# New keys of two heads handled together in a paged attention loop

### Which function is being tuned?

```python
        q = _rmsnorm(q, q_norm_w)
        k = _rmsnorm(k, k_norm_w)
...
        q = _rope(q, pos)
        k = _rope(k, pos)
        L = NPP * PSIZE
        kc = k_cache[block_table].reshape(bsz, L, HK, D)
        vc = v_cache[block_table].reshape(bsz, L, HK, D)
        k_all = jnp.concatenate([kc, k], axis=1)
        v_all = jnp.concatenate([vc, v], axis=1)
...
        scores = jnp.einsum('bqhd,bkhd->bhqk', q, k_all) * SCALE
        scores = jnp.where(valid[:, None, None, :], scores, -1e+30)
        probs = jax.nn.softmax(scores, axis=-1)
        o = jnp.einsum('bhqk,bkhd->bqhd', probs, v_all)
        o = o.reshape(bsz, seqlen, HQ * D)
        return jnp.einsum('bse,de->bsd', o, Wo)
```

### Which lines change?

Scores of the new keys are made with the queries as weights (128 columns) and the 32 keys moving, straight into query-major layout, so the turning round goes. The ring of score tiles has four places instead of three, laid out so that the 32 new-key columns of an even and an odd head stand side by side: one transpose handles both and gives 64 rows. ScalarE copies these 64 rows once per pair. The new V rows of odd heads are put on the 32 partitions beside those of even heads by 16 small DMAs on the SP queue, after the projection; batches alternate between the lower and the upper 64 partitions. Each head's new keys are then weighed by a matmul over 32 rows, the two heads on different row groups and output banks. The buffer for turned cached probabilities falls from two banks to one, and the output of four heads is copied out in two halves from two banks.

The diff (context mostly left out):

```diff
...
-NH = HK // GH
+SM_RING = 4
+HALF = P // 2
...
-    vn = m.new_v[:].rearrange("p (t n) -> p t n", t=NT)
+    new_v = m.new_v[:].rearrange("p (b n d) -> p b n d", b=B // 2, n=HK // 2)
+    vn = m.keys[:, 4096:4096 + 4 * L].rearrange("p (t n) -> p t n", t=NT)
...
-    new_rows = sb("new_rows", [P, NH * P])[:]
...
-    sm = sb("sm", [P, 3, KEYS + S])
-    mx = sb("mx", [P, 3])
-    nm = sb("nm", [P, 3])
+    sm = sb("sm", [P, SM_RING // 2, 2 * (KEYS + S)])
+    mx = sb("mx", [P, SM_RING])
+    nm = sb("nm", [P, SM_RING])
...
-    ptn = sb("ptn", [P, 2, TB, P])
+    ptn = sb("ptn", [P, 2, P])
...
-    pS, pT, pO = [bank[i] for i in (0, 1)], [bank[i] for i in (2, 3)], [bank[i] for i in (4, 5)]
-    pK = bank[6][:, HK * S:HK * S + NH * P]
-    pF, pN = bank[6][:, 0:HK * S].rearrange("p (g s) -> p g s", s=S), bank[7][0:S, 0:P]
+    pS, pT, pO = [bank[i] for i in (0, 1)], bank[2], [[bank[3], bank[4]], [bank[5], bank[6]]]
+    pF, pN = bank[7][:, 0:HK * S].rearrange("p (g s) -> p g s", s=S), bank[7][0:HALF, HK * S:HK * S + P]
...
-    pW, pM = [bank[i] for i in (6, 0)], [bank[i] for i in (3, 2)]
+    pW, pM = [bank[i] for i in (0, 1)], [bank[i] for i in (2, 3)]
...
-    new_scored, new_left = sem("new_scored"), sem("new_left")
-    new_turned, new_out, mask_ready, scored, maxed, nm_ready, probs_ready = (sem(n) for n in (
+    new_scored, new_turned, ptn_ready, new_weighed, new_v_in = (sem(n) for n in (
+        "new_scored", "new_turned", "ptn_ready", "new_weighed", "new_v_in"))
+    new_out, mask_ready, scored, maxed, nm_ready, probs_ready = (sem(n) for n in (
...
+    def probs(i):
+        at = (KEYS + 2 * S) * (i % 2)
+        return sm[:, i % SM_RING // 2, at:at + KEYS]
+    def new_probs(i):
+        at = KEYS + S * (i % 2)
+        return sm[:, i % SM_RING // 2, at:at + S]
+    def all_probs(i):
+        n = KEYS + S
+        return sm[:, i % SM_RING // 2, n * (i % 2):n * (i % 2 + 1)]
+    def rows_of_pair(p):
+        return HALF * (p // (HK // 2) % 2)
...
     def released(u):
...
+        for t in range(NT):
+            sp.wait_ge(v_ready, N_KC * (t + 1))
+            for j in range(TB):
+                for r in range(2):
+                    at = HALF * (j % 2) + S * r
+                    sp.dma_start(new_v[at:at + S, TB // 2 * t + j // 2],
+                                 vn[S * j:S * (j + 1), t].rearrange("p (n k d) -> p n k d", k=2, d=D)[:, :, r]
+                                 ).then_inc(new_v_in, 16)
...
-        pool.memset(ptn[:], 0.0).then_inc(cleared, 1)
...
-        pool.wait_ge(cleared, 2)
+        pool.wait_ge(cleared, 1)
...
+        pool.wait_ge(new_v_in, 16 * 2 * TB * NT)
         stage_k(1)
...
+                pe.wait_ge(ptn_ready, HK // 2 * (b - 1) + NEW_AT // 2)
...
-                last = pe.matmul(pK[S * (g % GH):S * (g % GH + 1), P * (g // GH):P * (g // GH + 1)],
-                                 kt[:, g, S * b:S * (b + 1)], q_of(b, g), start=True, stop=True)
+                last = pe.matmul(pF[:, g], q_of(b, g), kt[:, g, S * b:S * (b + 1)], start=True, stop=True)
...
-        def turn_new(b):
-            pe.wait_ge(new_left, b + 1)
-            for n in range(NH):
-                last = pe.transpose(pF[:, GH * n:GH * (n + 1)].rearrange("p g s -> p (g s)"),
-                                    new_rows[:, P * n:P * (n + 1)], m.ident[:])
-            last.then_inc(new_turned, 1)
...
         def scores(i):
...
-                pe.transpose(pT[i % 2][:, P * c:P * (c + 1)], sm[:, i % 3, P * c:P * (c + 1)], m.ident[:])
-            pe.transpose(pN, sm[:, i % 3, KEYS:], m.ident[:]).then_inc(p_turned, 1)
+                last = pe.transpose(pT[:, P * c:P * (c + 1)], probs(i)[:, P * c:P * (c + 1)], m.ident[:])
+            last.then_inc(p_turned, 1)
+        def turn_new(p):
+            i = 2 * p
+            pe.wait_ge(scaled, i + 2)
+            pe.wait_ge(new_out, min(i // HK + 1 + ((i + 1) % HK > NEW_AT), B))
+            if p:
+                pe.wait_ge(ptn_ready, p)
+            pe.transpose(pN, sm[:, p % (SM_RING // 2), KEYS:KEYS + 2 * S], m.ident[:]).then_inc(new_turned, 1)
+        def out_of(i):
+            return pO[i // GH % 2][i % 2][:, P * (i // 2 % 2):P * (i // 2 % 2 + 1)]
...
         def weigh(i):
...
-            out = pO[half % 2][:, P * (g % GH):P * (g % GH + 1)]
...
-                pe.wait_ge(ot_ready, half - 1)
+                pe.wait_ge(ot_ready, 2 * (half - 1))
...
-                pe.matmul(out, vg[:, b % 2, c, D * g:D * (g + 1)], pt[:, j, P * c:P * (c + 1)],
-                          start=(c == 0), stop=False)
-            pe.matmul(out, vn[:, b // TB, D * g:D * (g + 1)], ptn[:, j, b % TB], start=False,
-                      stop=True).then_inc(pv_done, 1)
+                last = pe.matmul(out_of(i), vg[:, b % 2, c, D * g:D * (g + 1)], pt[:, j, P * c:P * (c + 1)],
+                                 start=(c == 0), stop=False)
+            last.then_inc(pv_done, 1)
+        def weigh_new(p):
+            if p == 0:
+                pe.wait_ge(new_v_in, 16 * 2 * TB * NT)
+            pe.wait_ge(ptn_ready, p + 1)
+            for r in range(2):
+                b, g = divmod(2 * p + r, HK)
+                at = rows_of_pair(p) + S * r
+                pe.matmul(out_of(2 * p + r), new_v[at:at + S, b // 2, g // 2], ptn[at:at + S, p % 2], start=False,
+                          stop=True).then_inc(new_weighed, 1)
...
         def project_out(t):
-            pe.wait_ge(ot_ready, STEPS // GH // NT * (t + 1))
-            if t == 0:
-                pe.wait_ge(new_out, B)
-            else:
-                pe.wait_ge(maxed, STEPS)
+            pe.wait_ge(ot_ready, 2 * STEPS // GH // NT * (t + 1))
+            pe.wait_ge(maxed, STEPS - 1 + t)
...
-                turn_new(0)
         for i in range(STEPS):
             if i + 2 < STEPS:
                 scores(i + 2)
+            if i % HK == NEW_AT and i // HK + 1 < B:
+                new_scores(i // HK + 1)
...
                 project_out(0)
             turn_probs(i)
+            if i % 2:
+                turn_new(i // 2)
             if i:
                 weigh(i - 1)
-            if i % HK == NEW_AT and i // HK + 1 < B:
-                new_scores(i // HK + 1)
-            if i % HK == NEW_AT + 2 and i // HK + 1 < B:
-                turn_new(i // HK + 1)
+            if i and i % 2 == 0:
+                weigh_new(i // 2 - 1)
         weigh(STEPS - 1)
+        weigh_new(STEPS // 2 - 1)
...
-            act.activation(sm[:, i % 3], sm[:, i % 3], ACT.Exp, bias=nm[:, i % 3:i % 3 + 1], scale=SCALE,
+            j = i % SM_RING
+            act.activation(all_probs(i), all_probs(i), ACT.Exp, bias=nm[:, j:j + 1], scale=SCALE,
...
         def leave_probs(i):
-            b, j = i // HK % TB, i % 2
...
-            act.activation(pt[:, j], pT[j][:], ACT.Copy)
-            act.activation(ptn[S * b:S * (b + 1), j, b], pN, ACT.Copy).then_inc(pt_ready, 1)
-        act.wait_ge(cleared, 2)
+            act.activation(pt[:, i % 2], pT[:], ACT.Copy).then_inc(pt_ready, 1)
+        def leave_new(p):
+            at = rows_of_pair(p)
+            act.wait_ge(new_turned, p + 1)
+            if p >= 2:
+                act.wait_ge(new_weighed, 2 * (p - 1))
+            act.activation(ptn[at:at + HALF, p % 2], pN, ACT.Copy).then_inc(ptn_ready, 1)
...
-        def leave_new(b):
-            act.wait_ge(new_scored, b + 1)
-            if b:
-                act.wait_ge(new_turned, b)
-            act.activation(new_rows, pK, ACT.Copy).then_inc(new_left, 1)
-        leave_new(0)
...
         for i in range(STEPS):
...
             leave_probs(i)
-            if i % HK == NEW_AT + 1 and i // HK + 1 < B:
-                leave_new(i // HK + 1)
+            if i % 2:
+                leave_new(i // 2)
...
     def vector(dve):
         def rotate(r):
...
         def keep_v(u):
...
+            dve.wait_ge(normed, min(u, NR + 1) - 1)
...
         def start_batch(b):
...
-            dve.wait_ge(new_turned, b + 1)
+            dve.wait_ge(new_scored, b + 1)
...
         def maxes(i):
...
-            j = i % 3
+            j = i % SM_RING
...
-            if i >= 3:
-                dve.wait_ge(p_turned, i - 2)
-            dve.tensor_tensor_reduce(out=sm[:, j, 0:KEYS], in0=pS[i % 2][:], in1=mask[:, b % 2], scale=1.0,
+            if i >= SM_RING:
+                dve.wait_ge(new_turned, (i - SM_RING) // 2 + 1)
+            dve.tensor_tensor_reduce(out=probs(i), in0=pS[i % 2][:], in1=mask[:, b % 2], scale=1.0,
...
-            dve.tensor_copy(sm[:, j, KEYS:], fr[:, b % 2, g])
+            dve.tensor_copy(new_probs(i), fr[:, b % 2, g])
...
         def scale(i):
-            j, d = i % 3, i % 4
+            d = i % 4
...
-            dve.tensor_scalar(sm[:, j], sm[:, j], rden[:, d:d + 1], None, ALU.mult).then_inc(scaled, 1)
+            dve.tensor_scalar(all_probs(i), all_probs(i), rden[:, d:d + 1], None, ALU.mult).then_inc(scaled, 1)
...
         def leave_out(half):
...
-            dve.wait_ge(pv_done, GH * (half + 1))
```

(15 more changed lines are left out.)

### What does the profiler show before the change?

The page is one execution under the profiler, slowest core; times in us unless marked ns, Lnnn a source line. Parts: engine busy times, 40 slices in busy tenths (PEclk is TensorE's granted clock), DMA queues, the critical chain, the costliest instruction groups (busy, mean ns, idle before and its releaser), DMA issues.

```text
span 406.0 us, 6066 instructions; the slowest of 8 cores (394.8 to 406.0 us)
## 1 busy us (share of the span) xinstructions
PE 358.1 (88%) x2020; PEld 240.5 (59%) x2020; DVE 198.3 (49%) x584; ACT 185.2 (46%) x543; POOL 146.7 (36%) x263
## 2 busy tenths in 40 slices
PE   0125399999999999999999999999999789999996
PEld 0124264444444444476777777777877577777773
DVE  4952332445455451657676767676767624002001
ACT  3002021276988886445756666556766624000000
POOL 4877000266656535276363544536270000000000
PEclk9999999999999999999999999999999969999999
DMA  7967978999955405042606050413249960000000
GB/s 178 267 106 151 159 214 250 311 304 320 326 182 205 174 2 169 40 121 88 204 6 197 13 171 38 136 74 117 91 134 310 319 275 2 0 0 27 0 0 26
DMA packets 22144, 57.90 MB, mean 143 GB/s; under 512 B 2433, under 2 KB 11458, under 8 KB 19554
## 3 DMA queue, kind: packets, MB, share of 16 engines
q1 hardware_dynamic: 15890, 36.99, 31.4%
q0 software_dynamic: 5600, 19.43, 14.6%
q10 hardware_dynamic: 624, 1.10, 1.0%
HBM read 56.91 MB, written 0.61 MB: 142 GB/s over the span
## 4 chain that ended last, share of the span: by engine, by line
PE 44%; DMA 6%; POOL 2%; issue 1%; POOLq 1%; DVE 0%
PE bank L869 14%; PE bank L855 10%; PE bank L831 9%; DMA wqkv<-in_v_rows,v_idx 6%; PE bank L840 5%; PE bank L857 3%; PE bank L841 1%; POOL keys L730 1%; PE bank L811 1%; PE bank L877 0%; POOL wqkv L712 0%; POOLq L1114 0%; PE bank L819 0%; POOLq L725 0%; DVE x L1052 0%
## 5 line engine op out<-in xcount | busy, mean ns | idle before, releaser
L786 PE MATMUL bank<-wqkv,keys 128*128 128x512 f32 x192 | 86.1, 593 | 0.6 <-ACT keys L376 0.6
L855 PE MATMUL bank<-pt_t,wqkv 128*128 128x128 f32 x512 | 68.9, 278 | 4.1 <-DMA wqkv<-in_v_rows,v_idx 4.1
L948 ACT ACTIVATE sm_t<-sm_t,nm_t 128x544 f32<-128x544 f32 x64 | 47.9, 748 | 48.5 <-DVE nm_t L1030 47.5
L831 PE MATMUL bank<-keys,q 128*128 128x512 f32 x128 | 67.1, 607 | 0.0
L855 PEld LDWEIGHTS bank<-pt_t,wqkv 128*128 128x128 f32 x512 | 63.3, 195 | 5.2 <-issue 4.3
L730 POOL COPY keys<-wqkv 128x256 f32 x112 | 43.2, 438 | 57.3 <-issue 57.3
L956 ACT ACTIVATE pt_t<-bank 128x512 f32<-128x512 f32 x64 | 37.7, 588 | 50.9 <-PE bank L841 48.6
L786 PEld LDWEIGHTS bank<-wqkv,keys 128*128 128x128 f32 x192 | 34.8, 190 | 36.2 <-issue 36.2
L869 PE MATMUL bank<-wqkv,q 128*128 128x512 f32 x128 | 55.6, 595 | 0.0
L840 PEld LDWEIGHTS bank<-ident,sm_t 128*128 128x128 f32 x256 | 31.8, 142 | 36.8 <-issue 24.3
L1025 DVE CUSTOM_DVE_ANT_0 sm_t<-bank,rope,fmax_t 128x512 f32<-128x512 f32 x64 | 47.6, 744 | 6.7 <-PE bank L831 5.0
(11 more groups left out here) (153 smaller groups left out, 456.8 us busy)
## 6 DMA issues: line engine op xcount, KB each, us to landing
wqkv<-in_wqkv SPq DMA_DIRECT2D x11, 1024.0 KB, 8.0
wqkv<-in_k_pages SPq DMA_DIRECT2D x8, 1024.0 KB
wqkv<-in_wo SPq DMA_DIRECT2D x8, 1024.0 KB, 23.4
q<-kpad SPq DMA_DIRECT2D x4, 576.0 KB, 9.8
wqkv<-kpad SPq DMA_DIRECT2D x4, 576.0 KB, 9.0
wqkv<-in_wqkv ACTq DMA_DIRECT2D x1, 1024.0 KB
wqkv<-in_wb_t SPq DMA_DIRECT2D x1, 1024.0 KB, 11.1
keys<-in_xr SPq DMA_DIRECT2D x1, 512.0 KB, 5.9
```

Source lines behind the costliest of these rows:

```text
L786: last = pe.matmul(pJ[u % len(pJ)].rearrange("p g d -> p (g d)"), m.x2t[:, t, c], weights[:, n % W_RING, c], start=(c == 0), stop=(c == LC ...
L831: pe.matmul(pS[i % 2][:], q_of(b, g), kg[b % K_RING][:, :, g], start=True, stop=True).then_inc(scored, 1)
L855: pe.matmul(out, vg[:, b % 2, c, D * g:D * (g + 1)], pt[:, j, P * c:P * (c + 1)], start=(c == 0), stop=False)
L948: act.activation(sm[:, i % 3], sm[:, i % 3], ACT.Exp, bias=nm[:, i % 3:i % 3 + 1], scale=SCALE, accum_out=den[:, i % 4:i % 4 + 1]).then_in ...
```

### What were the times without the change?

| what | before |
|---|---|
| median of 3 runs | 407.16 us (406.48 to 407.69) |
| profiled execution, own time | 407.84 us |
| its span, slowest core (6) | 406.0 us |
| PE busy over the span | 358.1 us (88%) |
| DVE, ACT, POOL busy | 198.3, 185.2, 146.7 us |
| of 200 to 250 us: PE, PE weight loads | 50.00, 39.22 us |
| of 200 to 250 us: DVE, ACT, POOL | 35.07, 32.97, 20.57 us |
| granted PE clock there | 1.00 |

### What happened to the run time?

Run time went up by 1.4%.

The kernel got slower: 412.91 us median of four executions against 406.82 for the kernel before, ratio of times 1.0137 with a 95% interval of 1.0091 to 1.0184, some 5.6 us. Executions in which the cores of one die ran at a lower granted clock (here the one of 445.58 us, without which the median is 412.04) are left out of this and all other ratios. The profiled execution took 412.04 us, its slowest core (5) a span of 410.5 us against 406.0.

A forecast was written before the change was run, and what follows sets the result against it. TensorE was taken to set the pace. Per batch -0.39 to +0.51 us, -0.17 with the pair overlapping by three quarters; seven batches count, about -1.2 us. Forecast 405.7 us, range 401.5 to 410.0.

The forecast's parts named there:

- The price of the new scores: Attention loop, per batch: 16 passes loading 128 weight columns for 32 moving, about 1.75 us against 0.58, so +1.17.
- the term of the pair: New-key weighing, per batch: 16 passes over 32 rows, two heads on different row groups; fully overlapped -0.9 us, without overlap 0.
- The worst case: Attention loop: the two row groups do not overlap, each pass loading 128 weight columns one after another; kernel takes 410.7 us.
- The saving of four narrow transposes: Attention loop, per batch of eight steps: four narrow transposes instead of eight, -0.44 us.
- Moving V by DMA: New V rows: DMA starts at the last V copy, some 5 us before their first use; costs 0 to 1 us.
- ScalarE's small copy: First steps of the loop: copy no longer stands ahead of weighing, which may remove short waits, under 1 us.
- The end of the loop: From the scores of step 48 the last V gather runs on its own time; TensorE waits 4.08 us, shorter work lengthens it.

### Why was the prediction wrong?

The forecast was 405.7 us with a range of 401.5 to 410.0; the kernel took 412.91. The main cause of the slowdown is the new form of the new-key scores. TensorE has no idle time in the middle of the attention loop (50.00 of 50 us busy), and this form makes its train longer: 16 passes a batch, each of which loads 128 weight columns to move 32, hold the engine 1.71 us. Before, 16 passes with 32 weight columns ran four side by side on four column groups and took 0.58 us to the next scores, and the two turning transposes that fell away were 0.22. Put alone into the kernel before, this form made it take 411.22 us (ratio 1.0121, against 1.0137 for the whole change) and the time of a batch 21.97 us instead of 21.18.

The 0.98 us by which a batch got longer are +0.79 for this form, +0.67 for the pair's 32-row passes and -0.48 for all else that changed, above all the four narrow transposes that the pair saves. The forecast had the first of these about right. What put it on the wrong side was the second.

- **The price of the new scores** was forecast at +1.17 us a batch, less 0.22 for the transposes: +0.95. Measured alone: +0.79. The reason was right as to the moving side: with four times as many moving columns the 16 passes still took 1.79 us. That the weight load sets the 0.11 us of a pass agrees with this, but a fixed price of a pass would too. The size was a little high, because the old narrow passes had a hidden price: like the row groups they were entered and left with no load ahead, 0.09 us more before them and 0.10 behind.
- **The step that failed** is the term of the pair. I took the weighing of the new keys by 32-row passes, two heads on different row groups, as a gain of 0 to 0.9 us a batch from overlap and reckoned with about 0.65. It was a loss of 0.67 us a batch: with the two heads weighed over all 128 rows instead, the batch took 21.49 us instead of 22.16, and the kernel 408.89 us. Overlap was not what lacked. What I had left out is the change of form: around the pair the starts stand 0.09 and 0.11 us further apart than in the plain train, no weights are loaded ahead across it, and within the pair the first pass of each head waits for its own load. Together a pair took 0.62 us against 0.45 for four full-array passes. With two pairs in a row the second one added 0.23 us. The Trainium skill's page TensorEngine Tiling (Array Packing), under Key Properties, says that "Changing tiling mode (not just tile) drains the TensorE"; the gaps in this trace agree with it. The Trainium skill's page TensorE: Matmul & The Clock Gate, under LDWEIGHTS, has a load take as long as it has columns, whatever its rows; here the four 32-row loads of a pair had the same 128 columns each as full ones, and gained only by running two at a time.
- **The worst case was bounded wrongly.** I set the pair at no gain at worst and so came to 410.7 us, by way of loads that follow one another. The loads did run side by side; the time went into entering and leaving the form, which no bound of mine held. The saving of four narrow transposes a batch came as forecast: with the new scores in both, the kernel with pairs over all rows had a batch of 21.49 us against 21.97 for the kernel without pairs, 0.48 us less where 0.44 was reckoned.
- **Moving V by DMA** was forecast at 0 to 1 us. TensorE itself waited 0.3 us for it on the slowest core. But the second eight of the 16 small transfers could only start after the last V copy, at 169.64 us, and their issue alone took 5.87 us. GpSimd waits for them, so it began staging the second batch's keys at 178.95 us instead of 170.45, and that batch's V gather was issued 8.5 us later. On cores 4 and 7 TensorE then stood 0.68 and 1.65 us at weighing for V rows, a wait that neither the kernel before nor the one with the new scores alone has on any core. On cores 0, 1 and 6 it stood 0.59, 0.63 and 1.58 us at the same place, which the trace puts down to other engines. With the pair over all rows three cores waited there for V rows, up to 2.10 us, and with two pairs grouped all eight stood 0.55 to 0.92 us for the staged keys. So a faster train runs into this delay; no run takes the V transfers out alone, and what they cost of the kernel's time is open.
- **ScalarE's small copy** was to free short waits in the first steps, under 1 us: from the scores of step 2 to those of step 8 the slowest core took 0.4 us less, and a wait of 0.40 us for that copy, which the kernel before has there, is gone.
- **The end of the loop** was right: TensorE's wait for the last batch's V gather ends some 35 us after the scores of step 48 on the slowest core of both kernels, and a longer train shortens it (3.36 instead of 4.08 us). What I had not counted is the granted clock: in the stretch of 10 us around it, it was 0.83 instead of 0.66 of 2.4 GHz, a mix by time of 2.4 and 1.2 GHz. TensorE's passes stood at double distance for about 3 us after the wait instead of about 5, and from the wait's end to the output projection the slowest core took 14.46 us instead of 15.67, 1.2 us less. That the shorter wait is why the clock came back sooner is likely and was not tested.

### What carries over to other kernels?

When TensorE is the bottleneck, count its passes, and don't count a short one as cheap: here a float32 pass that stood alone took 0.11 us with 128 weight and 32 moving columns, with 32 and 128, and with 128 and 128 (with 512 moving columns 0.43). A short side pays when it lets several passes run side by side: as the weight side on four column groups, 16 passes took 0.58 us, as the moving side 1.71. Matmuls that use part of the array pay on the way in and out of that form, so a single pair between full-array work can lose even where it overlaps; put several such groups back to back, or leave them full. Taking work from an engine with slack (here ScalarE, 5.6 of 50 us less) bought nothing here.

### What did the hardware show that I had not expected?

- Entering and leaving a partial-array form cost about 0.39 us a visit: 0.62 us for a lone pair less the 0.23 us that a further pair added.
- Two 32-row passes on different row groups ran fully side by side once in that form: four passes, weight loads included, in 0.23 us against 0.45 for full ones.
- Eight DMAs of 64 KB inside SBUF took 5.87 us to issue on one queue, about 0.7 us each; all 16 had a median of 3.3 us from issue to landing (timeline of the SP queue, changed kernel, from the last V copy on):

```profile
169.64 5.87 SPq L727 DMA_DIRECT2D new_v<-keys  x8
```
